# First own slot of every two quads: PSUM read by ScalarE and product on GpSimd

### What does this kernel compute?

```python
p = inputs[:, rowidx]          # (2048, 780, 64), field i
q = inputs[:, colidx]          # (2048, 780, 64), field j
out = jnp.einsum('bie,fie,bif->bi', p, param, q)    # param (64, 780, 64)
return out[:, None, :]
```

### What was edited?

Of the three own slots of every two quads, the first (`("own", d, 0)`) is no longer read by VectorE. ScalarE copies it from PSUM into one of two new SBUF buffers `spill`, and GpSimd, in its order of tiles, multiplies that buffer with `xo` into `low`. That is 5 slots in each chunk, 20 of 780. Waits on `prod_ready` now count only VectorE's slots (`BY_DVE`); PSUM positions of the 20 slots are released by `spill_ready`, and `xo` buffers and sums that depend on them wait for `spill_prod_ready`. ScalarE handles copies and sums in TensorE's order. To make room, `mult` has 15 buffers where it had 18.

```diff
--- before.py
+++ after.py
@@ -28,12 +28,13 @@
 GROUP = 5
 WSLOTS = 6
 MOVING = 4
-MULT = 18
+MULT = 15
 LOW = 14
 HIGH = 4
 TILES = 4
 LAG = 10
 OWN = 4
+SPILL = 2
 OUTS = 4
 
 
@@ -78,6 +79,9 @@
 
 ORDER = pe_order()
 SLOT_AT = [p for p, (what, _) in enumerate(ORDER) if what == "slot"]
+
+SPILLED = [FIRST_SLOT[j] for j, (_, (kind, _, k)) in enumerate(ALL) if kind == "own" and k == 0]
+BY_DVE = [v - sum(s < v for s in SPILLED) for v in range(FIRST_SLOT[-1] + 1)]
 SUMS_AT = [p for p, (what, _) in enumerate(ORDER) if what == "sums"]
 
 
@@ -113,6 +117,7 @@
         wT = sb("wT", [P, WSLOTS, GROUP * P])
         low = sb("low", [P, LOW, 2, CH])
         high = sb("high", [P, HIGH, 2, CH])
+        spill = sb("spill", [P, SPILL, 2, CH])
         o_blk = sb("o_blk", [P, OUTS, CH])
         pick4 = sb("pick4", [P, 64])
         pick2 = sb("pick2", [P, 64])
@@ -127,6 +132,8 @@
         w_ready = [sem(f"w_ready{i}") for i in range(WSLOTS)]
         t_ready = sem("t_ready")
         prod_ready = sem("prod_ready")
+        spill_ready = sem("spill_ready")
+        spill_prod_ready = sem("spill_prod_ready")
         fold_ready = sem("fold_ready")
         sums_done = sem("sums_done")
         sums_out = sem("sums_out")
@@ -149,6 +156,9 @@
 
         def ps_sums(g):
             return ps[:, SUMS_AT[g] % RING, 0, :]
+
+        def by_spill(first, end):
+            return sum(FIRST_SLOT[first] <= v < FIRST_SLOT[end] for v in SPILLED)
 
         block = ctx.enter_context(nc.Block())
 
@@ -157,7 +167,12 @@
             def wait_position_free(p):
                 if p >= RING:
                     what, i = ORDER[p - RING]
-                    pe.wait_ge(prod_ready if what == "slot" else sums_out, i + 1)
+                    if what == "sums":
+                        pe.wait_ge(sums_out, i + 1)
+                    elif i in SPILLED:
+                        pe.wait_ge(spill_ready, SPILLED.index(i) + 1)
+                    else:
+                        pe.wait_ge(prod_ready, BY_DVE[i + 1])
 
             def wait_w(v):
                 if v % GROUP == 0:
@@ -175,7 +190,9 @@
 
             def sums(g):
                 first, end = g * TILES, (g + 1) * TILES
-                pe.wait_ge(prod_ready, FIRST_SLOT[end])
+                pe.wait_ge(prod_ready, BY_DVE[FIRST_SLOT[end]])
+                if by_spill(first, end):
+                    pe.wait_ge(spill_prod_ready, by_spill(0, end))
                 pe.wait_ge(fold_ready, FOLDS[end])
                 wait_position_free(SUMS_AT[g])
                 for j in range(first, end):
@@ -236,6 +253,8 @@
 
             for j, (ch, (kind, a, b)) in enumerate(ALL):
                 v, f = FIRST_SLOT[j], FOLDS[j]
+                if v in SPILLED:
+                    continue
                 wait_low_free(j)
                 if kind == "own":
                     n = own_no(ch, a, b)
@@ -251,21 +270,42 @@
 
         @block.gpsimd
         def _(pool):
-            for j in range(len(ALL)):
-                if NSLOT[j] == 2:
-                    pool.wait_ge(prod_ready, FIRST_SLOT[j] + 2)
+            for j, (ch, (_, a, b)) in enumerate(ALL):
+                if FIRST_SLOT[j] in SPILLED:
+                    i = SPILLED.index(FIRST_SLOT[j])
+                    n = own_no(ch, a, b)
+                    pool.wait_ge(own_ready[n % OWN], 16 * (n // OWN + 1))
+                    pool.wait_ge(spill_ready, i + 1)
+                    if j >= LOW:
+                        pool.wait_ge(sums_done, (j - LOW) // TILES + 1)
+                    pool.tensor_tensor(low[:, j % LOW, :, :], spill[:, i % SPILL, :, :], xo[:, n % OWN, :, :],
+                                       ALU.mult).then_inc(spill_prod_ready, 1)
+                elif NSLOT[j] == 2:
+                    pool.wait_ge(prod_ready, BY_DVE[FIRST_SLOT[j] + 2])
                     pool.tensor_tensor(low[:, j % LOW, :, :], low[:, j % LOW, :, :], high[:, FOLDS[j] % HIGH, :, :],
                                        ALU.add).then_inc(fold_ready, 1)
 
         @block.scalar
         def _(act):
-            for g in range(NGROUPS):
+            def spill_slot(i):
+                act.wait_ge(t_ready, SPILLED[i] + 1)
+                if i >= SPILL:
+                    act.wait_ge(spill_prod_ready, i - SPILL + 1)
+                act.activation(spill[:, i % SPILL, :, :], ps_slot(SPILLED[i]), ACT.Copy).then_inc(spill_ready, 1)
+
+            def out_sums(g):
                 act.wait_ge(sums_done, g + 1)
                 if g >= OUTS:
                     act.wait_ge(stored[g % OUTS], 16 * (g // OUTS))
                 act.activation(o_blk[:, g % OUTS, :], ps_sums(g), ACT.Copy).then_inc(sums_out, 1)
                 act.wait_ge(sums_out, g + 1)
                 act.dma_start(out[g], o_blk[:, g % OUTS, :]).then_inc(stored[g % OUTS], 16)
+
+            for what, i in ORDER:
+                if what == "sums":
+                    out_sums(i)
+                elif i in SPILLED:
+                    spill_slot(SPILLED.index(i))
             for i in range(OUTS):
                 act.wait_ge(stored[i], 16 * ((NGROUPS - 1 - i) // OUTS + 1))
 
@@ -284,14 +324,18 @@
                 if n >= MULT:
                     pch, pq = divmod(n - MULT, NQ - 1)
                     end = tile_no(pch, ("fold", 2 * NQ - 1, pq)) + 1
-                    sp.wait_ge(prod_ready, FIRST_SLOT[end])
+                    sp.wait_ge(prod_ready, BY_DVE[FIRST_SLOT[end]])
                 sp.dma_start(mult[:, n % MULT, :, :], xm[ch, q]).then_inc(mult_ready[n % MULT], 16)
 
             def load_own(ch, d, k):
                 n = own_no(ch, d, k)
                 if n >= OWN:
                     pch, i = divmod(n - OWN, NQ // 2 * 3)
-                    sp.wait_ge(prod_ready, FIRST_SLOT[tile_no(pch, ("own", i // 3, i % 3)) + 1])
+                    old = FIRST_SLOT[tile_no(pch, ("own", i // 3, i % 3))]
+                    if old in SPILLED:
+                        sp.wait_ge(spill_prod_ready, SPILLED.index(old) + 1)
+                    else:
+                        sp.wait_ge(prod_ready, BY_DVE[old + 1])
                 sp.dma_start(xo[:, n % OWN, :, :], xd[ch, 3 * d + k]).then_inc(own_ready[n % OWN], 16)
 
             def load_w(g):
```

### What does the profiler show before the change?

The page is one execution under the profiler, slowest core; times in us unless marked ns, Lnnn a source line. Parts: engine busy times, 40 slices in busy tenths (PEclk is TensorE's granted clock), DMA queues, the critical chain, the costliest instruction groups (busy, mean ns, idle before and its releaser), DMA issues.

```text
span 917.5 us, 12452 instructions
## 1 busy us (share of the span) xinstructions
PE 899.3 (98%) x4800; PEld 339.5 (37%) x4800; DVE 886.5 (97%) x788; ACT 64.0 (7%) x106; POOL 838.8 (91%) x364
## 2 busy tenths in 40 slices
PE   6999999999999999999999999999999999999996
PEld 2333333333333333333333333333333333333332
DVE  5999999999999999999999999999999999999995
ACT  0000000000000000000000000000000000000000
POOL 2899999999889999999978999999997999999997
PEclk9999999999999999999999999999999999999998
DMA  9843342437654524424675454342657435424210
GB/s 358 315 160 130 134 158 84 149 126 288 241 194 156 179 81 165 154 94 149 239 260 184 156 178 137 111 161 84 231 189 279 167 129 180 153 92 149 93 49 34
DMA packets 57225, 150.75 MB, mean 164 GB/s; under 512 B 6352, under 2 KB 6352, under 8 KB 57168
## 3 DMA queue, kind: packets, MB, share of 16 engines
q1 hardware_dynamic: 42048, 122.44, 38.6%
q10 hardware_dynamic: 15120, 27.53, 8.1%
HBM read 122.42 MB, written 27.53 MB: 163 GB/s over the span
## 4 chain that ended last, share of the span: by engine, by line
PE 98%; DMA 1%; issue 1%; DVE 0%; SPq 0%; DVEq 0%; ACT 0%
PE ps L172 76%; PE ps L186 22%; DMA moving<-xv 1%; DVE high L235 0%; DVEq L103 0%; ACT o_blk L266 0%; SPq L288 0%; SPq L295 0%; SPq L300 0%; SPq L280 0%; DVEq L234 0%
## 5 line engine op out<-in xcount | busy, mean ns | idle before, releaser
L257 POOL TENSOR_TENSOR low<-low,high 128x1024 f32<-128x1024 f32 x360 | 838.6, 2371 | 72.2 <-DVE high L235 71.9
L172 PE MATMUL ps<-moving,wT 64*128 64x512 f32 x3120 | 705.9, 600 | 8.1 <-DMA wT<-w 5.2
L172 PEld LDWEIGHTS ps<-moving,wT 64*128 64x128 f32 x3120 | 290.1, 187 | 424.1 <-issue 277.7
L235 DVE TENSOR_TENSOR low<-ps,mult 128x1024 f32<-128x1024 f32 x360 | 436.3, 1212 | 9.7 <-PE ps L172 9.5
L235 DVE TENSOR_TENSOR high<-ps,mult 128x1024 f32<-128x1024 f32 x360 | 435.9, 1211 | 0.0
L186 PE MATMUL ps<-low,pick 128*32 128x512 f32 x1680 | 203.1, 600 | 7.0 <-issue 4.1
L266 ACT ACTIVATE o_blk<-ps 128x512 f32<-128x512 f32 x105 | 62.7, 597 | 850.3 <-PE ps L186 850.3
L186 PEld LDWEIGHTS ps<-low,pick 128*32 128x32 f32 x1680 | 49.4, 109 | 149.0 <-DVE low L235 79.7
L235 DVE TENSOR_TENSOR low<-ps,xo 128x1024 f32<-128x1024 f32 x60 | 71.1, 1212 | 10.9 <-PE ps L172 10.9
L266 ACT ACT_TABLE_LOAD x1 | 1.3, 1283 | 0.7 <-PEq L342 0.7
L218 DVE MEMSET pick<- 128x64 f32 x1 | 0.1, 112 | 0.8 <-PEq L342 0.8
## 6 DMA issues: line engine op xcount, KB each, us to landing
wT<-w SPq DMA_DIRECT2D x156, 320.0 KB, 3.0
xo<-xd SPq DMA_DIRECT2D x60, 512.0 KB, 6.2
out<-o_blk ACTq DMA_DIRECT2D x105, 256.0 KB, 2.1
moving<-xv SPq DMA_DIRECT2D x40, 512.0 KB, 4.5
mult<-xm SPq DMA_DIRECT2D x36, 512.0 KB, 7.3
```

The lines of the kernel that those rows point to most:

```text
L172: mm = pe.matmul(ps_slot(v)[:, u, :], wT[rows, v // GROUP % WSLOTS, v % GROUP * P:v % GROUP * P + P], x_pair[rows, :], start=True, stop=True)
L235: dve.tensor_tensor(to, ps_slot(v), by, ALU.mult).then_inc(prod_ready, 1)
L257: pool.tensor_tensor(low[:, j % LOW, :, :], low[:, j % LOW, :, :], high[:, FOLDS[j] % HIGH, :, :], ALU.add).then_inc(fold_ready, 1)
```

### What were the times without the change?

| | before |
|---|---|
| median of 3 runs | 920.11 us |
| profiled execution, its own time | 919.36 us |
| span of the profile | 917.5 us |
| TensorE matmul busy | 899.3 us (98%), 4800 matmuls |
| VectorE busy | 886.5 us (97%) |
| GpSimd busy | 838.8 us (91%) |
| ScalarE busy | 64.0 us (7%) |
| mean granted TensorE clock | 0.997 |

### What was predicted before the run?

GpSimd was taken to bound the changed kernel: 17.4 + 883 + 6.2 = 907 us, with about 2 us of starving a span of 909 us, hence about 911 us with profiled-execution and median offsets; range 906.5 to 918 us.

### Faster or slower?

The kernel needs nearly the same time, 0.44% less.

The changed kernel takes 916.43 us (median of five runs, 914.86 to 916.94) against 920.07 us, a ratio of 0.9956 with a 95% interval of 0.9941 to 0.9970: 3.6 us faster, where 9 us had been forecast. The profiled span is 914.4 us against 917.5 us.

What follows compares the result with a forecast made beforehand.

Steps and rivals of the forecast that it cites:

- VectorE sets the pace: Kernel before: VectorE's 780 slots need about 884 us, more than TensorE's 869 us or GpSimd's 838.6 us busy.
- TensorE's 869 us: TensorE's total work before the change: 780 slots at 0.855 us plus 105 groups of sums at 1.92 us.
- VectorE saves 23 us, ScalarE's copies cost nothing: 20 products leave VectorE, 23 us, leaving 861 us; ScalarE's 20 copies, 24 us at most, fit its 850 us of waiting.
- A multiply costs what an add costs, 47 us on GpSimd: GpSimd's 20 new multiplies, priced like adds of the same form, add 47 us; it needs 380 x 2.33 = 885 us.
- GpSimd becomes the engine that sets the end, and the gain is what is left of its idle time: Whole run: GpSimd's 379 operations after 17.4 us take 883 us, with the tail 907 us; the gain is not 23 us.
- The smaller `mult` ring: VectorE's `mult` buffers: fewer of them cost nothing, since their loads wait for folds of an earlier chunk.
- The feared way to the slower side: GpSimd's backlog exceeds four buffers and ten slots of lag, TensorE stops at sums: about 925 us; slower by over 0.2%: 0.10.
- The tail: End of the run, from the start of the last sums at 911.32 us to 917.5 us: 6.2 us, kept after the change.

### Why was the prediction right in direction and wrong in size?

A slot is one PSUM position of products, read by VectorE (or, if moved, by ScalarE). A stretch is the 5 to 9 slots between two groups of sums with the first of these sums, and its length runs from the start of one group to the start of the next.

The main cause of the outcome: TensorE and VectorE are coupled through four PSUM positions, so that each stretch takes the time of whichever engine is slower in that stretch, and relief given to VectorE elsewhere is lost as waiting (VectorE's waits for TensorE rose from 20.4 to 36.1 us). Of the 20 slots taken off VectorE, 12 lie in stretches of 9 slots, where VectorE needs 9 x 1.131 = 10.18 us and TensorE 9.78 us. These fell from 10.20 to 9.87 us on average: seven to 9.78 us, three to 9.88 us, and two not at all (10.16 and 10.18 us), since in them the moved slot is the seventh, while the sums wait for the position of the sixth. Six lie in stretches that TensorE sets anyway or ahead of the first sums, and two share one stretch of 8 slots. That is 4.1 us in the body of the kernel (3.8 us net, as one other stretch became 0.3 us longer) out of 22.6 us of products (20 x 1.131).

Point by point:

- "VectorE sets the pace" was half right. It sets 66 of the 101 stretches looked at (8 and 9 slots); in the 35 with 5 to 7 slots TensorE does. The prediction compared totals, 884 against 869 us, where a maximum had to be taken for each stretch. (Its 884 us is 780 x 1.131 = 882 us.)
- TensorE's 869 us was too low. It counted a group of sums as 1.92 us and a slot as 0.855 us. Start to start, a slot is 0.858 us and sums cost 2.055 us with the change-over, so TensorE needs 780 x 0.858 + 105 x 2.055 = 885 us, as much as VectorE. With VectorE's products cut to 384 of 512 columns, hence out of the way, the kernel still took 906.79 us, span 904.5 us, against 919.86 us beside it. Little more than 13 us was ever to be had.
- "VectorE saves 23 us, ScalarE's copies cost nothing" held as work: ScalarE's copies took 1.02 us each, 20.5 us in all, and the mean of no class of stretch rose by more than 0.01 us.
- "A multiply costs what an add costs, 47 us on GpSimd" held: 47.4 us. The Trainium skill, "GPSIMD Engine Reference", "4.1 Engine selection", puts two-input elementwise work on GpSimd at about twice VectorE's time; the trace agrees, with 2.33 against 1.13 us in a row, where VectorE takes one of its two inputs from PSUM and GpSimd both from SBUF.
- "GpSimd becomes the engine that sets the end, and the gain is what is left of its idle time" is the step that failed. From the summed work, 380 x 2.33 = 885 us, and a first fold at 17.4 us it gave a span of 907 to 909 us, against a measured 914.4 us, and a gain of 9 us against 3.6 us. The direction came out right because VectorE does set the longer stretches; that 916.43 us lies within the stated range of 906.5 to 918 us owes nothing to the GpSimd step. GpSimd is busy 97% of the time, but it follows VectorE: with its operations halved in width (883.6 to 491.5 us busy) every class of stretch kept its length to 0.01 us. Of the 3.5 us by which that kernel's span was shorter, 1.1 us were there before GpSimd's first narrower fold and 2.4 us came behind the last slot, where the last sums do wait for GpSimd's last fold.
- The smaller `mult` ring was said to cost nothing. It was not run alone, so this is not shown; the trace has no wait of VectorE that is put down to a `mult` load, before or after.
- The feared way to the slower side, GpSimd's backlog stopping TensorE at the sums, did not occur. VectorE waited 1.0 us in four places without a releaser that the profile names, but it did so with GpSimd's work halved too (0.9 us in four places). One of these lengthened its stretch of 8 slots from 9.05 to 9.38 us, and the same stretch took 9.39 us in the two edited kernels that also have the smaller ring. What VectorE waited for there stays open, and the smaller `mult` ring is not excluded as the cause.
- The tail was taken as fixed at 6.2 us. It became 6.8 us: TensorE waits 4.38 instead of 4.07 us for the last folds, and more of the last sums then runs at half clock (3.64 instead of 3.06 us).

Two runs show the place to be decisive. The same relief spread evenly (each product cut from 1.131 to 1.102 us, 22.4 us in all) saved 8.5 us in the stretches and gave 911.76 us. Moving the second own slot of every two quads instead of the first, also 20 products but most of them in 8-slot stretches, where only 0.12 us each is to be had, saved 1.8 us in the stretches and gave 918.98 us, no measurable gain over 919.86 us. Of its 3.2 us of span above the changed kernel 2.0 us lie in the stretches; the rest is a later start and a longer tail.

### What carries over to other kernels?

Where two engines of nearly equal load meet through a few buffers, sum the maximum of the two over stretches as short as the buffers, and take the maximum of whole totals only as a lower bound. Ask which buffer the next waiting instruction takes: work taken away behind the read of that buffer comes too late for the stretch. Read the price of a stage from start to start of what follows, since change-overs (0.2 us for each group of sums here) are in no instruction's duration. A follower engine at 97% need not limit anything: look whether the stretches change when it is lightened, and look for relief that falls in the stretches where the relieved engine is the slower one.

### What did the runs show of the hardware?

Going from 64-row slot matmuls to the 128 x 32 sums costs TensorE 0.097 us, start to start, where it waits for no one (a last slot of 0.955 instead of 0.858 us, in every stretch of 5 to 7 slots, and in all stretches where VectorE's products are cut to 384 columns); coming back costs 0.104 us in the first slot. In the 8-slot stretches that VectorE sets, the last slot takes 1.06 to 1.08 us; this holds the wait for VectorE too and is not a price of the change-over. In the tail TensorE idles for 4 us or so, and the granted clock, 1.00 up to there, is seen to fall to 0.50 (2.4 to 1.2 GHz) in the last microseconds, here in the windows of the changed kernel (stretch, its length, busy time of each engine, then granted clock, DMA share and GB/s):

```profile
900.00:906.00 6.00, 3.23 (x24) 0.73 (x20) 4.14 (x4) 0.60 (x1) 6.00 (x4) 1.00 0.12 44
906.00:909.00 3.00, 1.39 (x8) 0.46 (x12) 0.00 (x0) 0.00 (x0) 1.51 (x1) 0.56 0.00 0
909.00:914.40 5.40, 2.25 (x12) 0.22 (x4) 0.00 (x0) 0.60 (x1) 0.00 (x0) 0.50 0.13 49
```

The last 16 matmuls took 3.06 us before (idle gap of 4.07 us), 3.64 us after (4.38 us), and 1.92 us in the kernel with the half-width GpSimd work (3.75 us), where the granted clock was still 1.00. With VectorE's products at 384 columns the gap was 3.83 us, the clock fell to 0.50 and they took 3.34 us. The difference between 3.64 and 1.92 us alone is 1.7 us of the 3.5 us by which the kernel with the half-width GpSimd work was shorter.
